# The order of steps in the attention part of a decoder layer's last stage: a new table of places

## The chip, the cores and the metric

One core of one Trainium2 chip runs the whole kernel. The metric is the device time of one execution in microseconds; the median of several runs is compared.

## The reference, cut to what matters

The kernel computes one pre-norm decoder layer on x (8, 512, 256): causal self-attention with 16 heads, cross-attention, and a last stage of a small attention and a mixture of experts. Only that last stage matters here:

```python
nx = _rmsnorm(X, g1)                       # X is layernorm(x)
Q = (nx @ Wq.T).reshape(B, S, H, dk).transpose(0, 2, 1, 3)   # H = 4, dk = 64
Kc, Vc = nx @ Wkc.T, nx @ Wvc.T            # one key and one value head
scores = jnp.einsum('bhsd,btd->bhst', Q, Kc) * scale
out = jnp.einsum('bhst,btd->bhsd', jax.nn.softmax(scores, axis=-1), Vc)
X = X + out.transpose(0, 2, 1, 3).reshape(B, S, d) @ Wo.T
nx = _rmsnorm(X, g2)
rw = jax.nn.softmax(xf @ Wr.T + expert_bias, axis=-1)        # xf: nx in rows
topw, topi = jax.lax.top_k(rw, 2)          # 2 of 8 experts, weights by softmax
shared = _swiglu(xf, sW1, sW2, sW3)
# specialist: the two chosen experts' swiglu of xf, weighted
return X + (shared + specialist)
```

## The kernel before

The kernel has three stages behind one another: self-attention, cross-attention, and `moe_block`, which is `moe_attention` and then `moe_experts`. `moe_attention` is the part in question. It takes the 8 batches of 512 rows one after the other, each batch being 4 tiles of 128 rows, and does the small attention, the router, the shared expert, and the scatter of the rows to the experts' regions in DRAM. Products are made in float16 with each operand split in a high and a low part, three matmuls for one.

Each engine has its own program. In it several generators (threads) each go over the batches, and every step of a thread begins with `yield at(engine, step, b, i)`, which gives a number: batch b times `TURN` (46.0) plus the place of that step in the table `PLACE`. `side_by_side` (line 130) always lets that thread go on whose next step has the smallest number. The numbers are used for nothing else: they order instructions when the program is built, and on the chip semaphores alone say when a step may run. A thread's own steps keep their order whatever their numbers. So an engine works on three or four batches at a time: one in the front, one in the scores, one behind.

The steps, in the order of a batch's way:

- N1 (VectorE, statistics, L1904 to L1911), NP1 (GpSimd, the scales), NP2 (GpSimd, L1930, centering), N4 (ScalarE L1939 the high half, VectorE L1945 the low half, `h_n_lo`).
- XT (TensorE transposes `h_n_hi`, then `h_n_lo`, into `pf`, L83; VectorE copies, L2420), QK and V (TensorE, L2162, L2139; ScalarE the high parts, VectorE the low).
- MX 0 to 7 (TensorE, L2178: score tiles into the two banks `pf`; VectorE takes each bank's maximum, L2434, into `f_NM`; each MX waits for the maxima of the MX before it), NM (transpose of the maxima; SP sends them to the row MR, L2695).
- S 0 to 7 (TensorE, L2198: scores with the maxima taken off, into two banks `pS`; ScalarE exponentials, L2350, into `f_PR`), AV 0 to 7 (TensorE, L2211), AD 0 to 3 (GpSimd, L2600: sums of pairs of exponentials), PU 0 to 3 (TensorE, L2221: row sums), PC (ScalarE copies the first pair's values).
- NORM 0 and 1 (ScalarE: Ln and Exp of the sums, L2363, L2365; VectorE multiplies, L2442, L2446), YS (ScalarE L2369, GpSimd L2606: high and low half), WO 0 and 1 (TensorE, L2247; VectorE, L2451).
- F1 (ScalarE squares, L2376), NP3 (GpSimd), F3 (ScalarE L2381, VectorE L2531, N2's halves), XR (GpSimd, L2618), FT 0 and 1 (TensorE transposes, VectorE copies L2537), RT (router, TensorE L2139; VectorE `f_L`, L2460), H1, H3 (TensorE L2255 into `pb`; tanh on ScalarE, products on VectorE L2543, L2549, low half on GpSimd L2622), O (TensorE L2298, VectorE L2556).
- R1, R2, R3, RK (the router's small steps, almost all on VectorE), SC 0 to 3 (GpSimd: two indirect DMAs each, L2633), SPLIT (ScalarE L120, VectorE L126: the experts' weights into high and low, two a turn), TB (20 small steps of VectorE behind batch 5).

Between steps of one engine there is no reordering: whatever stands behind a waiting step on its engine waits too.

Of the kernel before, what the change touches and what calls it, by code (L numbers as in the profile page):

```python
# [11 lines left out]
ACT = mybir.ActivationFunctionType  # L12
# [18 lines left out]
class Names:  # L31
# [5 lines left out]
    def sb(self, name, shape, dt):  # L37
        return self.mem.enter_context(self.nc.sbuf_tensor(f"{self.prefix}_{name}", shape, dt))
# [1815 lines left out]
class MoeHead:  # L1854
# [58 lines left out]
    def scales(self, eng, b):  # L1913
# [8 lines left out]
        eng.wait_ge(self.s_m2, b + 1)  # L1922
        eng.tensor_scalar(self.m3[:, :], self.m2[:, :], RMS_EPS, None, ALU.add).then_inc(self.s_m3, 1)
        eng.wait_ge(self.s_m3, b + 1)
# [21 lines left out]
                                     in1=self.n16[0][:, t, :], op0=ALU.mult, op1=ALU.subtract).then_inc(self.s_nlo, 1)  # L1946


RMS_EPS = 1e-6


def moe_block(nc, keep, mem, k, x_res, out_dram, d, B, head):
    NE = 9
    ER = NE - 1
    n2 = max(1, B // 4)
    groups = [Group(nc, 0, 0, B - n2, ER), Group(nc, 1, B - n2, n2, ER)]

# [16 lines left out]

    shared["back"] = nc.dram_tensor("back", [2 * P * (B * TT + sum(g.tiles for g in groups)), C], F32, kind="Internal").ap()
    tables = shared["tables"] = Tables(names, groups, shared, ER)
    shared["rows"] = Rows(names, groups, tables, shared["sent"], shared["zero_rows"], head.xr, ER)
    with ExitStack() as inner:
        moe_attention(nc, keep, inner, k, x_res, d, B, groups, shared, head)
    with ExitStack() as inner:  # L1980
        moe_experts(nc, keep, inner, k, x_res, out_dram, B, groups, shared)


def moe_attention(nc, keep, mem, k, x_res, d, B, groups, shared, head):
# [61 lines left out]
    RK = sb("RK", [P, TT, ER], F32)  # L2046
# [30 lines left out]
    def group_end(b):  # L2077
# [4 lines left out]

    TURN = 46.0
    PLACE = {
# [6 lines left out]
        ("ACT", "S"): (60.41, 63.24, 68.15, 73.53, 77.11, 81.3, 83.76, 84.97), ("ACT", "PC"): (78.08,), ("ACT", "NORM"): (84.83, 97.35),  # L2093
        ("ACT", "YS"): (91.66, 103.51), ("ACT", "F1"): (116.25,), ("ACT", "F3"): (119.92,), ("ACT", "H1"): (139.86, 149.38),
        ("ACT", "H3"): (153.12, 159.41), ("ACT", "R1"): (151.56,), ("ACT", "R3"): (171.64,), ("ACT", "SPLIT"): (20.41, -8.45),
        ("DVE", "N1"): (-41.2,), ("DVE", "N4"): (-0,), ("DVE", "XT"): (2.76, 3.53), ("DVE", "QK"): (7.89, 9.94, 13.41),
        ("DVE", "MX"): (14.59, 20.72, 28.45, 31.39, 34.22, 36.5, 39.09, 42.33), ("DVE", "NORM"): (89.36, 100.31), ("DVE", "WO"): (108.57, 116.24),
        ("DVE", "F3"): (125.36,), ("DVE", "FT"): (129.22, 130.01), ("DVE", "RT"): (140.31,), ("DVE", "H1"): (142.74, 149.38),
        ("DVE", "H3"): (150.16, 154.24), ("DVE", "O"): (169.19, 169.2), ("DVE", "R1"): (151.56,), ("DVE", "R2"): (163.06,),
        ("DVE", "R3"): (173.38,), ("DVE", "RK"): (173.39,), ("DVE", "SPLIT"): (51.71, 39.16),  # L2100
        ("POOL", "NP1"): (-39.46,), ("POOL", "NP2"): (-1.73,), ("POOL", "YS"): (92.69, 104.14), ("POOL", "NP3"): (119.92,),
        ("POOL", "XR"): (126.36,), ("POOL", "H3"): (161.47, 161.47), ("POOL", "SC"): (186.73, 193.66, 199.55, 200.69),
        ("POOL", "AD"): (69.51, 76.23, 90.5, 90.5),
        ("SP", "MR"): (51.29,),
# [28 lines left out]
    def tensor_program(eng):  # L2133
# [9 lines left out]
        def front(b):  # L2143
            for h in range(2):
                yield at("PE", "XT", b, h)
                eng.wait_ge((s_nhi, s_nlo)[h], TT * (b + 1))
                if h == 0:
                    after(eng, s_ne, b)
                else:
                    after(eng, s_red, 16 * b)  # L2150
                turned(eng, pf[h], n16[h], k).then_inc(s_xt, 1)
            for c in range(3):
                yield at("PE", "QK", b, c)
                if c < 2:
# [12 lines left out]
            narrow(pf[1], [z[:, :, P:P + D] for z in w["wkv"]], xT, D).then_inc(s_v, 1)
# [417 lines left out]
    def gpsimd_program(eng):  # L2585
# [503 lines left out]
```

## Time and profile before

| | us |
|---|---|
| median of 3 runs | 1910.51 |
| lowest and highest run | 1899.76, 1911.28 |
| span of the profiled execution | 1903.9 |
| TensorE busy in it | 1742.9 |
| VectorE busy | 1403.2 |
| ScalarE busy | 1177.5 |
| GpSimd busy | 1099.9 |

The span runs from the first to the last instruction of the profiled execution. `moe_attention` lies from about 1285 us to about 1681 us of it. A row of the timeline gives the start, the duration, the engine, the line, the operation with its output and inputs by the program's names, and in square brackets the idle time before it with what ended it.

### The profile page before, as it was taken

The numbers are of one execution on the slowest core, as the hardware profiler recorded it, in microseconds if no ns is written. First come the engines' busy times: TensorE is split into PE (matmuls) and PEld (weight loads), VectorE is DVE, ScalarE is ACT, GpSimd is POOL, SyncE is SP. The second block draws the span as 40 slices with busy tenths as digits, with TensorE's granted clock in tenths as the row PEclk, the third lists the DMA queues.
The fourth block names the chain that finished last, engine by engine and source line by source line (L and its number), as shares of the span: only waits on it lengthen the run. The fifth ranks groups of instructions, "written<-read, shape, count | busy, mean of one in ns | idle before, by whom it ended". The sixth has DMA issues, their size and how long they took to land. (4 is left out here: it accounts for less than half of the span.)

```text
span 1903.9 us, 46707 instructions
## 1 busy us (share of the span) xinstructions
PE 1742.9 (92%) x16915; PEld 993.3 (52%) x16915; DVE 1403.2 (74%) x3433; ACT 1177.5 (62%) x2285; POOL 1099.9 (58%) x1102
## 2 busy tenths in 40 slices
PE   6999999999999999987999999987998999799994
PEld 4667666776667676753333333322333434356663
DVE  5877676766667676647788888866799897867677
ACT  2766565655556565536788888883666666445552
POOL 3677665666666566654444443123667776657665
PEclk8999999999999999989999999997999999899997
DMA  6433333222323333143222233201001111234465
GB/s 197 114 69 68 68 68 68 66 56 60 71 64 68 69 79 68 46 86 67 61 58 57 52 67 57 51 11 40 23 24 48 48 51 35 70 87 141 117 214 203
DMA packets 102546, 141.38 MB, mean 74 GB/s; under 512 B 16400, under 2 KB 66352, under 8 KB 102320
## 3 DMA queue, kind: packets, MB, share of 16 engines
q1 hardware_dynamic: 95408, 119.44, 26.4%
q0 software_dynamic: 6912, 18.95, 2.8%
q8 instruction: 139, 2.28, 0.5%
q14 instruction: 87, 0.71, 0.1%
HBM read 53.77 MB, written 33.90 MB: 46 GB/s over the span
## 5 line engine op out<-in xcount | busy, mean ns | idle before, releaser
L827 POOL TENSOR_TENSOR a_P_lo<-a_PR,a_P_hi 128x384 f16<-128x384 f32 (+1 forms) x384 | 379.3, 1003 | 271.0 <-ACT a_PR L636 125.3
L1477 DVE TENSOR_REDUCE x_NM<-x_pm 128x1 f32<-128x512 f32 x512 | 321.4, 683 | 70.6 <-PE x_pm L1214 67.8
L745 DVE CUSTOM_DVE_ANT_0 a_pm<-a_pm,a_causal 128x128 f32<-128x128 f32 (+3 forms) x512 | 243.1, 511 | 134.2 <-PE a_pm L516 130.2
L1397 ACT ACTIVATE x_PR<-x_pS 128x512 f32<-128x512 f32 x512 | 283.6, 595 | 65.5 <-PE x_pS L1230 60.6
L636 ACT ACTIVATE a_PR<-a_pS 128x384 f32<-128x384 f32 (+1 forms) x384 | 202.2, 527 | 150.7 <-PE a_pS L540 146.0
L639 ACT ACTIVATE a_P_hi<-a_pS 128x384 f16<-128x384 f32 (+1 forms) x384 | 203.4, 530 | 26.7 <-PE a_pa L559 26.6
L516 PE MATMUL a_pm<-a_KA,a_QA 128*128 128x128 f16 (+3 forms) x512 | 124.9, 304 | 40.7 <-issue 20.7
L1242 PE MATMUL x_pa<-x_PR,x_V 128*32 128x256 f32 x2048 | 159.6, 394 | 0.1
L538 PE MATMUL a_pS<-a_QA,a_KA 128*128 128x512 f16 (+3 forms) x512 | 152.8, 302 | 2.4 <-ACT a_P_hi L639 1.7
L539 PE MATMUL a_pS<-a_QB,a_KB 128*128 128x512 f16 (+3 forms) x512 | 148.2, 302 | 0.0
L557 PE MATMUL a_pa<-a_V_hi,a_P_hi 128*128 128x65 f16 x1280 | 135.8, 194 | 0.9 <-POOL a_P_lo L827 0.8
L558 PE MATMUL a_pa<-a_V_lo,a_P_hi 128*128 128x64 f16 x1280 | 135.8, 192 | 0.0
L559 PE MATMUL a_pa<-a_V_hi,a_P_lo 128*128 128x65 f16 x1280 | 134.9, 193 | 0.0
L557 PEld LDWEIGHTS a_pa<-a_V_hi,a_P_hi 128*128 128x128 f16 x1280 | 117.7, 97 | 14.6 <-POOL a_P_lo L827 2.8
L558 PEld LDWEIGHTS a_pa<-a_V_lo,a_P_hi 128*128 128x128 f16 x1280 | 117.1, 98 | 7.1
L559 PEld LDWEIGHTS a_pa<-a_V_hi,a_P_lo 128*128 128x128 f16 x1280 | 117.3, 97 | 0.0
L2804 PE MATMUL e_pH<-m_w_hi,e_xt 128*128 x320 | 108.7, 379 | 1.5 <-ACT e_xt L2856 1.3
L540 PE MATMUL a_pS<-mask_kq,idb 128*128 128x128 bf16 x512 | 106.3, 220 | 0.0
L2600 POOL TENSOR_TENSOR f_PR<-f_PR 128x1024 f32<-128x1024 f32 x32 | 79.1, 2479 | 41.5 <-PE f_pv L2211 28.8
L1558 POOL TENSOR_TENSOR x_res<-x_res,x_OT 128x256 f32<-128x256 f32 x32 | 23.6, 739 | 134.8 <-DVE x_OT L1486 134.8
L2434 DVE TENSOR_REDUCE f_NM<-f_pf 128x1 f32<-128x512 f32 x128 | 82.1, 682 | 24.8 <-PE f_pf L2178 24.1
L402 PE MATMUL a_pp<-a_xT_hi,first_keys 128*128 128x512 f16 x256 | 97.6, 381 | 2.6 <-DVE a_xT_lo L700 2.3
(418 smaller groups left out, 5063.1 us busy)
## 6 DMA issues: line engine op xcount, KB each, us to landing
a_QA<-a_nat_q_hi SPq DMA_DIRECT2D x128, 128.0 KB, 2.3
first_keys<-sent SPq DMA_DIRECT2D x80, 129.0 KB
a_KA<-a_nat_k_hi SPq DMA_DIRECT2D x64, 128.0 KB, 2.3
a_KA<-a_nat_k_lo SPq DMA_DIRECT2D x64, 128.0 KB, 2.4
a_QB<-a_nat_q_lo SPq DMA_DIRECT2D x64, 128.0 KB, 2.3
a_KB<-a_nat_k_hi SPq DMA_DIRECT2D x64, 128.0 KB, 2.3
e_ga<-back SPq DMA_DIRECT2D x16, 512.0 KB, 6.4
first_keys<-in_w SPq DMA_DIRECT2D x12, 512.0 KB, 3.8
```

The costliest lines, as they stand in the source:

```text
L538: eng.matmul(o, KA[:, par, side, pair, ks], QA[:, u % RQ, side, pair, qs], start=True, stop=False)
L539: eng.matmul(o, KB[:, par, side, pair, ks], QB[:, u % RQ, side, pair, qs], start=False, stop=False)
L557: eng.matmul(out, hi, V_hi[:, u % 2, kc, j, 0:D + 1], start=(kc == 0 and t == 0), stop=False, skip_group_check=True)
L558: eng.matmul(out[:, 0:D], hi, V_lo[:, u % 2, kc, j, :], start=False, stop=False, skip_group_check=True)
L559: m = eng.matmul(out, lo, V_hi[:, u % 2, kc, j, 0:D + 1], start=False, stop=(kc == t), skip_group_check=True)
L636: eng.activation(PR[:, m % RF, 0:n], pS[i % 2][:, 0:n], ACT.Exp, scale=SCALE).then_inc(s_e, 1)
L639: eng.activation(P16[0][:, m % RH, 0:n], pS[i % 2][:, 0:n], ACT.Exp, scale=SCALE).then_inc(s_eh, 1)
L745: eng.tensor_tensor_reduce(out=pm[i % 2][:, 0:n], in0=pm[i % 2][:, 0:n], in1=causal[:, T - n:T], scale=1.0, scalar=NEG, op0=ALU.add, op1=A ...
L827: eng.tensor_tensor(P16[1][:, m % RH, 0:n], PR[:, m % RF, 0:n], P16[0][:, m % RH, 0:n], ALU.subtract).then_inc(s_el, 1)
L1242: m = eng.matmul(pa[2 * D * j:2 * D * (j + 1), q], V[:, b % 2, kc, GH * g + j, :], PR[:, kc, j, q], start=(kc == 0 and half == 0), stop=(k ...
L1397: eng.activation(PR[:, kc, j, :], pS[i % 2][:, :], ACT.Exp, scale=SCALE).then_inc(s_e, 1)
L1477: eng.tensor_reduce(NM[:, v % 2, c:c + 1], ring_bank("max", v, n)[:, :], AX.X, ALU.max, negate=True).then_inc(s_red, 1)
```

## The change

The table of places is taken out of `moe_attention` and stands as `MOE_PLACE` ahead of it, with other numbers for nearly every step; the turn stays 46.0. The functions `at` and `at_split` read the new table. No step, wait, tile or instruction is added or taken away. Cut to the entries whose new order the prediction speaks of, and the functions:

```diff
+MOE_TURN = 46.0
+MOE_PLACE = {
+    ("PE", "XT"): (3.682, 3.391),
+    ("PE", "QK"): (5.632, 5.221, 9.594),
...
+    ("PE", "MX"): (12.741, 18.825, 22.718, 28.022, 30.23, 34.064, 35.861, 43.305),
+    ("PE", "NM"): (44.88,),
+    ("PE", "S"): (50.595, 62.187, 68.509, 74.071, 76.997, 80.726, 82.976, 87.727),
+    ("PE", "AV"): (68.748, 75.741, 74.179, 79.49, 85.663, 81.56, 90.141, 91.041),
+    ("PE", "PU"): (76.198, 81.61, 93.161, 91.138),
+    ("PE", "WO"): (110.523, 113.195),
+    ("PE", "FT"): (127.19, 128.673),
+    ("PE", "RT"): (136.35,),
+    ("PE", "H1"): (121.352, 141.949),
...
+    ("ACT", "N4"): (-1.357,),
...
+    ("ACT", "S"): (59.063, 64.019, 70.162, 71.748, 73.293, 76.277, 89.934, 91.159),
...
+    ("ACT", "NORM"): (80.794, 86.432),
...
+    ("ACT", "F3"): (113.585,),
...
+    ("DVE", "N1"): (-55.046,),
+    ("DVE", "N4"): (3.453,),
+    ("DVE", "XT"): (6.759, -11.481),
...
+    ("DVE", "MX"): (8.722, 23.295, 27.626, 29.276, 37.711, 31.607, 48.919, 47.418),
...
+    ("DVE", "F3"): (125.321,),
...
+    ("DVE", "RT"): (142.064,),
+    ("DVE", "H1"): (144.072, 154.368),
...
+    ("POOL", "NP3"): (115.392,),
...
+    ("POOL", "SC"): (180.659, 195.345, 195.63, 201.216),
+    ("POOL", "AD"): (82.841, 63.67, 87.706, 87.986),
...
-    TURN = 46.0
-    PLACE = {
-        ("PE", "XT"): (0, 0.01), ("PE", "QK"): (5.1, 5.11, 7.9), ("PE", "V"): (13.72,),
-        ("PE", "MX"): (14.58, 18.08, 20.72, 29.11, 31.41, 35.32, 37.99, 40.82), ("PE", "NM"): (44.96,),
-        ("PE", "S"): (51.29, 61.8, 65.06, 71.48, 77.1, 78.75, 81.31, 83.77), ("PE", "AV"): (66.29, 70.12, 76.22, 77.54, 82.48, 84.02, 84.57, 88.38),
-        ("PE", "PU"): (75.7, 79.67, 91.39, 93.33), ("PE", "WO"): (107.68, 110.95), ("PE", "FT"): (125.96, 129.51), ("PE", "RT"): (131.78,),
-        ("PE", "H1"): (134.28, 140.39), ("PE", "H3"): (145.48, 151.85), ("PE", "O"): (165.87, 165.88), ("PE", "RK"): (170.1,),
-        ("ACT", "N4"): (-1.73,), ("ACT", "QK"): (7.73, 9.93, 13.41), ("ACT", "V"): (13.72,), ("ACT", "NM"): (45.27,),
-        ("ACT", "S"): (60.41, 63.24, 68.15, 73.53, 77.11, 81.3, 83.76, 84.97), ("ACT", "PC"): (78.08,), ("ACT", "NORM"): (84.83, 97.35),
-        ("ACT", "YS"): (91.66, 103.51), ("ACT", "F1"): (116.25,), ("ACT", "F3"): (119.92,), ("ACT", "H1"): (139.86, 149.38),
...
-        ("DVE", "N1"): (-41.2,), ("DVE", "N4"): (-0,), ("DVE", "XT"): (2.76, 3.53), ("DVE", "QK"): (7.89, 9.94, 13.41),
-        ("DVE", "MX"): (14.59, 20.72, 28.45, 31.39, 34.22, 36.5, 39.09, 42.33), ("DVE", "NORM"): (89.36, 100.31), ("DVE", "WO"): (108.57, 116.24),
-        ("DVE", "F3"): (125.36,), ("DVE", "FT"): (129.22, 130.01), ("DVE", "RT"): (140.31,), ("DVE", "H1"): (142.74, 149.38),
...
-        ("POOL", "NP1"): (-39.46,), ("POOL", "NP2"): (-1.73,), ("POOL", "YS"): (92.69, 104.14), ("POOL", "NP3"): (119.92,),
-        ("POOL", "XR"): (126.36,), ("POOL", "H3"): (161.47, 161.47), ("POOL", "SC"): (186.73, 193.66, 199.55, 200.69),
-        ("POOL", "AD"): (69.51, 76.23, 90.5, 90.5),
...
-        return b * TURN + PLACE[engine, step][i]
+        return b * MOE_TURN + MOE_PLACE[engine, step][i]
```

## Rows read from the trace of the kernel before

**Rows 1.** The page's first part: busy us, share of the span, instructions.
```profile
PE 1742.9 (92%) x16915; PEld 993.3 (52%) x16915; DVE 1403.2 (74%) x3433; ACT 1177.5 (62%) x2285; POOL 1099.9 (58%) x1102
```

**Rows 2.** Stretches: length, busy us of each engine, granted clock, DMA share, GB/s.
```profile
1380.00:1430.00 50.00, 44.54 (x328) 19.20 (x327) 46.20 (x92) 32.79 (x61) 31.88 (x23) 0.97 0.08 23
...
1480.00:1530.00 50.00, 47.60 (x363) 20.66 (x361) 44.02 (x94) 33.16 (x66) 39.78 (x36) 1.00 0.21 68
...
1295.00:1305.00 10.00, 5.06 (x17) 1.07 (x13) 8.33 (x15) 3.52 (x8) 2.81 (x3) 0.71 0.23 57
...
1650.00:1660.00 10.00, 5.95 (x40) 4.31 (x40) 6.03 (x15) 2.78 (x11) 3.80 (x5) 0.66 0.35 108
```

**Rows 3.** Waits of TensorE, 1330 to 1640 us: total, times, longest.
```profile
PE f_pf L83 <- DVE h_n_lo L1945: 14.9, 6, 3.0
```

**Rows 4.** Timeline of TensorE, one steady turn: start, duration, what.
```profile
1486.39 0.39 PE L2178 MATMUL f_pf<-f_K_hi,f_Q_hi 64*128 64x512 f16 x2
...
1497.74 0.39 PE L2178 MATMUL f_pf<-f_K_hi,f_Q_hi 64*128 64x512 f16 x2
...
1499.92 0.39 PE L2198 MATMUL f_pS<-f_Q_hi,f_K_hi 64*128 64x512 f16 x2
...
1500.80 0.38 PE L2178 MATMUL f_pf<-f_K_hi,f_Q_hi 64*128 64x512 f16 x2
...
1505.81 0.38 PE L2178 MATMUL f_pf<-f_K_hi,f_Q_hi 64*128 64x512 f16 x2
...
1511.43 0.39 PE L2178 MATMUL f_pf<-f_K_hi,f_Q_hi 64*128 64x512 f16 x2
...
1518.39 0.62 PE L83 MATMUL f_pf<-id,h_n_lo 128*128 128x128 f16 x8 [2.40 <-DVE h_n_lo L1945]
...
1529.61 0.39 PE L2178 MATMUL f_pf<-f_K_hi,f_Q_hi 64*128 64x512 f16 x2
```

**Rows 5.** VectorE: line 1945 as a group (ns, min/median/max), then timeline rows.
```profile
L1945 DVE SCALAR_TENSOR_TENSOR h_n_lo<-first_queries,h_r,h_n_hi x24: 471/478/2580, 1277.6 to 1562.2; 128x256 f16<-128x256 f32 x24
...
1309.54 1.66 DVE L1945 SCALAR_TENSOR_TENSOR h_n_lo<-first_queries,h_r,h_n_hi 128x256 f16<-128x256 f32 x4
...
1513.67 4.66 DVE L1945 SCALAR_TENSOR_TENSOR h_n_lo<-first_queries,h_r,h_n_hi 128x256 f16<-128x256 f32 x4
...
1520.60 1.39 DVE L1904 BATCH_NORM_STATS2 h_st<-x_res 128x6 f32<-128x256 f32 x4
...
1522.44 0.17 DVE L1911 TENSOR_SCALAR h_ve<-h_mv 128x4 f32<-128x4 f32 x1
```

**Rows 6.** Timeline of GpSimd in the same turn.
```profile
1500.08 2.66 POOL L2600 TENSOR_TENSOR f_PR<-f_PR 128x1024 f32<-128x1024 f32 x1 [2.25 <-PE f_pv L2211]
...
1506.03 4.86 POOL L1930 TENSOR_SCALAR first_queries<-x_res,h_mv,h_rs 128x256 f32<-128x256 f32 x4 [0.17 <-issue]
1510.86 5.12 POOL L2600 TENSOR_TENSOR f_PR<-f_PR 128x1024 f32<-128x1024 f32 x2
```

**Rows 7.** VectorE beside scatters that GpSimd issues from 1638.5 to 1643.4.
```profile
1640.08 0.62 DVE L1803 TENSOR_TENSOR m_LE<-m_LE,m_DE 128x448 f32<-128x448 f32 x1
```

**Rows 8.** Timeline of VectorE: F3's low half and MX 4's maxima.
```profile
1499.64 3.77 DVE L2531 SCALAR_TENSOR_TENSOR m_N<-first_queries,f_r,m_N 128x256 f16<-128x256 f32 x4
1503.34 1.28 DVE L2434 TENSOR_REDUCE f_NM<-f_pf 128x1 f32<-128x512 f32 x2
```

**Rows 9.** Timeline of ScalarE: NORM 0 and N4.
```profile
1507.11 1.28 ACT L2363 ACT_TABLE_LOAD   x1
1508.40 0.60 ACT L2363 ACTIVATE f_RS<-f_pu 128x512 f32<-128x512 f32 x1
...
1511.80 1.70 ACT L1939 ACTIVATE h_n_hi<-first_queries,h_r 128x256 f16<-128x256 f32 x4
```

**Rows 10.** Waits of TensorE, 1255 to 1345 us (the part fills).
```profile
PE f_pf L2178 <- DVE f_NM L2434: 4.9, 9, 2.2
```

**Rows 11.** Waits of TensorE, 1600 to 1690 us (the part drains).
```profile
PE f_pb L2298 <- POOL f_H_lo L2622: 4.8, 2, 4.2
```

More of the change, by code:

```diff
@@ L1946, in normal_low @@
                                      in1=self.n16[0][:, t, :], op0=ALU.mult, op1=ALU.subtract).then_inc(self.s_nlo, 1)
+MOE_TURN = 46.0
+MOE_PLACE = {
+    ("PE", "XT"): (3.682, 3.391),
+    ("PE", "QK"): (5.632, 5.221, 9.594),
+    ("PE", "V"): (10.522,),
+    ("PE", "MX"): (12.741, 18.825, 22.718, 28.022, 30.23, 34.064, 35.861, 43.305),
[7 more added lines that the diff above has]
+    ("PE", "H1"): (121.352, 141.949),
+    ("PE", "H3"): (143.843, 150.377),
+    ("PE", "O"): (162.255, 160.926),
+    ("PE", "RK"): (173.487,),
+    ("ACT", "N4"): (-1.357,),
+    ("ACT", "QK"): (14.074, 4.928, 17.958),
+    ("ACT", "V"): (15.698,),
+    ("ACT", "NM"): (45.435,),
+    ("ACT", "S"): (59.063, 64.019, 70.162, 71.748, 73.293, 76.277, 89.934, 91.159),
+    ("ACT", "PC"): (75.098,),
+    ("ACT", "NORM"): (80.794, 86.432),
+    ("ACT", "YS"): (97.498, 108.753),
+    ("ACT", "F1"): (116.839,),
+    ("ACT", "F3"): (113.585,),
+    ("ACT", "H1"): (139.504, 144.255),
+    ("ACT", "H3"): (159.838, 151.258),
+    ("ACT", "R1"): (148.857,),
+    ("ACT", "R3"): (163.342,),
+    ("ACT", "SPLIT"): (22.646, -13.236),
+    ("DVE", "N1"): (-55.046,),
+    ("DVE", "N4"): (3.453,),
+    ("DVE", "XT"): (6.759, -11.481),
+    ("DVE", "QK"): (13.83, 16.179, 17.354),
+    ("DVE", "MX"): (8.722, 23.295, 27.626, 29.276, 37.711, 31.607, 48.919, 47.418),
+    ("DVE", "NORM"): (95.053, 107.561),
+    ("DVE", "WO"): (115.401, 107.859),
+    ("DVE", "F3"): (125.321,),
+    ("DVE", "FT"): (139.268, 138.917),
+    ("DVE", "RT"): (142.064,),
+    ("DVE", "H1"): (144.072, 154.368),
+    ("DVE", "H3"): (128.489, 156.749),
+    ("DVE", "O"): (166.927, 172.584),
+    ("DVE", "R1"): (160.96,),
+    ("DVE", "R2"): (165.302,),
+    ("DVE", "R3"): (178.725,),
+    ("DVE", "RK"): (177.999,),
+    ("DVE", "SPLIT"): (58.65, 51.757),
+    ("POOL", "NP1"): (-35.006,),
+    ("POOL", "NP2"): (-4.79,),
+    ("POOL", "YS"): (96.915, 107.949),
+    ("POOL", "NP3"): (115.392,),
+    ("POOL", "XR"): (132.16,),
+    ("POOL", "H3"): (163.19, 162.137),
+    ("POOL", "SC"): (180.659, 195.345, 195.63, 201.216),
+    ("POOL", "AD"): (82.841, 63.67, 87.706, 87.986),
+    ("SP", "MR"): (53.352,),
+}
@@ L2112, in at @@
         if step == "TB":
-            return b * TURN + PLACE["DVE", "RK"][0] + 0.1 + GAP * i
+            return b * MOE_TURN + MOE_PLACE["DVE", "RK"][0] + 0.1 + GAP * i
         if step in ("TL", "LD"):
-            return (groups[1].first - 1) * TURN + PLACE["DVE", "RK"][0] + GAP * Tables.STEPS + (0.01 if step == "TL" else 1.0)
-        return b * TURN + PLACE[engine, step][i]
+            return (groups[1].first - 1) * MOE_TURN + MOE_PLACE["DVE", "RK"][0] + GAP * Tables.STEPS + (0.01 if step == "TL" else 1.0)
+        return b * MOE_TURN + MOE_PLACE[engine, step][i]
     def at_split(engine, n):
@@ L2121, in at_split @@
         if n < SHARED - ATT:
-            return PLACE["PE", "MX"][0] + 6 * n + (1.3 if engine == "DVE" else 0)
+            return MOE_PLACE["PE", "MX"][0] + 6 * n + (1.3 if engine == "DVE" else 0)
         n -= SHARED - ATT
-        return (n // 2 + 1) * TURN + PLACE[engine, "SPLIT"][n % 2]
+        return (n // 2 + 1) * MOE_TURN + MOE_PLACE[engine, "SPLIT"][n % 2]
     def over(thread, first=0):
```

5 lines of the change are left out of this document (removed).

## The prediction

> **What bounds the kernel now.** I read first the page's span and busy times: TensorE works 92% of the 1903.9 us [rows 1]. Only the attention part of the last stage is touched, so I read the table of stretches next: in its steady part TensorE is busy 44.5 to 47.6 of every 50 us and VectorE 44 to 46 [rows 2]. Two engines are nearly full there, so an order that frees one can run into the other. The stretch where the part fills and the one where it drains have TensorE at 5 to 6 of 10 us [rows 2].
>
> Then the list of TensorE's waits over the six steady turns. One wait matters: the transpose of the low half (XT 1) waits for VectorE's `normal_low` (N4), 14.9 us in 6 waits [rows 3]; the answer's other six rows are 1.7 us and less. The timeline of TensorE gives the turn: first score tile for the maxima (MX 0) at 1486.39 and again at 1529.61, so 43.2 us, of which 2.4 is that wait and 40.8 is work [rows 4]. The most that a better order can return in the steady part is therefore some 15 to 20 us, 0.8 to 1% of the kernel.
>
> **What the change does.** No instruction is added or removed. `side_by_side` always issues the thread whose next step has the smallest place, so the numbers count only through the order they give on each queue. I sorted the steps of a steady turn by that rule, with the old numbers and with the new. What differs, engine by engine:
>
> TensorE: AV 6, RT and PU 3 now stand between MX 7 and XT 1; S 0 of the new batch stands ahead of QK 0; MX 5 stands right behind AV 3 (it stood four steps later, behind S 6); S 3, AV 1 and AV 2 stand behind MX 3. VectorE: the statistics N1 of a later batch move from behind XT and H1 to ahead of RT, H1 and XT. ScalarE: NORM 0 moves ahead of S 6, N4 ahead of S 7, F3 ahead of S 3. GpSimd: the scatter SC 0 moves ahead of YS 0, SC 2 ahead of YS 1, NP3 ahead of AD 0. SP's order does not change.
>
> **Step 1, the wait that goes.** Between MX 7's end (1511.8) and XT 1 TensorE had 4.2 us of work (until 1518.4 less 2.4): H1, AV 7, NM, PU 2, XT 0. AV 6, RT and PU 3 add about 2.7 us, so XT 1 is reached 6.9 us behind MX 7. VectorE's N4 ended 6.5 us behind MX 7 [rows 4, 5]. Even with N4 as slow as now, the 2.4 us wait is covered: minus 14.9 us over six turns.
>
> How long will N4 be? Its four instructions took 1.66 us together in batch 1, and 4.66 in the steady turn; of single ones the least is 471 ns and the most 2580 [rows 5]. The slow one starts at 1513.7 and GpSimd's addition AD 3 ends at 1516.0; the fast ones come after [rows 5, 6]. So an instruction of this kind waits for the end of GpSimd's running one. In the new order AD 3 starts some 1.7 us behind MX 7 (it waits for the exponential of S 7) and SC 0, not YS 0, follows it. A product of two SBUF tiles took 0.62 us in the middle of such scatters [rows 7], so the rest of N4 runs free and ends 5.7 us behind MX 7.
> By the Trainium skill, page "SBUF — State Buffer", section "Who interferes with whom", a VectorE instruction with two SBUF inputs and a GpSimd instruction that reads SBUF exclude each other, whoever starts first, for the whole instruction. A reading in which the two only slow each other by a ratio (4.66 to 1.66) would end N4 0.8 us later; step 2 would be 0.8 us dearer in each of five turns, the sum 4 us more. The trace's 2580 beside 471 ns agrees with the page.
>
> **Step 2, statistics ahead of RT and XT.** N1 takes 2.0 us (1520.60 to 1522.61) [rows 5]. TensorE's second H1 needs the logits, which now stand behind it: N4's end 5.7, plus 2.0, plus 0.2, is 7.9 behind MX 7; TensorE is there at 7.4. A wait of 0.5, with the hop between engines 0.6. QK 0 needs both copies XT on VectorE: 5.7 + 2.0 + 0.6 (RT) + 0.6 (H1) + 1.3 = 10.2, while TensorE comes there at 10.3, covered by H1 and S 0. Bounds: nothing, and all of N1, 2.0. I take 0.6, in five turns (the last has no statistics left): plus 3.0 us.
>
> **Step 3, MX 5 behind AV 3.** MX 5 writes the banks whose maxima of MX 4 VectorE must first have taken, and on VectorE those stand behind F3. In the old turn TensorE took, start to start, 2.18 us for an MX, a PU and an AV (0.3, 0.9 and 1.0) and 0.88 for an S [rows 4]; the new row MX 3, S 3, AV 1, AV 2, PU 0, MX 4, S 4, AV 3 sums to 6.1, with the hops between forms 6.4 us. VectorE: MX 3 until 1.7, the O step until 2.3, then F3, whose four instructions took 3.77 us where GpSimd's AD 1 (2.66 us) ran [rows 6, 8]. In the new order AD 0 stands behind NP3 and overlaps the beginning of F3, and AD 1 starts at about 3.7 behind AV 2 and the exponential of S 3, ending at 6.1 to 6.4. F3 ends at about 6.8, the maxima (1.28) at 8.0. So TensorE waits from 6.4 to 8.0. Old: VectorE was just as late, but MX 5 came at 1505.81, after the maxima's end at 1504.6 [rows 4, 8], so nothing was seen. If F3's instructions slipped in ahead of AD 1, it would end at 3.9 and the wait is nothing; the other bound is 2.0. I take 1.5, six times: plus 9.0 us. This is the step that I trust least.
>
> **Step 4, NORM 0 ahead of S 6.** Two table loads (1.28 each) and two activations (0.60 each) [rows 9], 3.8 us, now stand between the exponentials of S 5 and S 6. From S 5's end the latter is done at 1.2 + 3.8 + 1.1 = 6.1; TensorE needs it for S 7, which it reaches after FT 0, RK, PU 1, MX 6, FT 1, S 6, AV 4, AV 5, 5.6 us. The first bank is free at 5.6, the second at 6.1: a wait of 0.3, seven times, plus 2.1. Bounds nothing and 1.0. S 7's exponential behind N4 (1.70 [rows 9]) is covered: AV 7 comes 3.3 us behind MX 7, the exponential ends at 1.7.
>
> **Edits taken as nothing:** S 0 ahead of QK 0 (the row of maxima has had AV 7, PU 2, PU 3, XT and H1 to travel); SC 2 ahead of YS 1 (WO 0 stands one S later, and GpSimd gets its statistics earlier); if that cover is gone WO 0 waits one scatter pair, 2.4 us.
>
> **Fill and drain.** VectorE now makes the statistics before the first XT copies, plus 2.0 us on TensorE's first QK; it wins back about 1 because the first weight split stands earlier, so that less than the 4.9 us of waits for maxima remain [rows 10]. Drain: the longest wait is for H's low half, 4.8 us [rows 11], behind the same number of scatters in either order; WO 0 and O 0 come one step early against it: plus 1.
>
> **Sum.** -14.9 + 3.0 + 9.0 + 2.1 + 1 + 1 = +1.2 us on the span of 1903.9. The median of the runs, 1910.5, lies 6.6 above that span, and I keep the distance: 1912.
>
> **Rivals.**
> A, the waits of steps 2 to 4 do not appear. For it: they are each small and two lean on hops; against it: VectorE has only some 4 us free in a turn and TensorE's idle 2.4 is part of what let it keep up [rows 2]. Then 1910.5 - 14.9 = 1896; with the fill's waits gone too, 1891. Chance 0.22, a quarter of it below minus 1%.
> B, slower: ScalarE's N4 now stands ahead of S 7's exponential and needs GpSimd's NP2, 4.86 us [rows 6], behind XR and so behind F3. From MX 3, F3's end 6.8 + 2.4 + 4.9 + gaps is 14.3, ScalarE is there at 15.3: a slack of 1.0. Once F3 is later than that, every us goes to S 7, AV 7, AD 3 and through AD 3 to N4. From F3 4 us late it costs 3 a turn: 1911 + 18 = 1929. For it: the same engines already wait for each other; against it: nothing in the rows makes F3 that late. With steps 2 to 4 at their upper bounds (12 + 10 + 7, fill and drain 4, less 14.9) it is 1929 too. Chance 0.15.
> C, the order is new but TensorE's idle time is only moved, or the granted clock (0.97 in one of the two steady stretches, 1.00 in the other [rows 2], about 1.5 us in 50) falls more or less often: 1905 to 1916, chance 0.05.
> My forecast, the trade: chance 0.58, own range 1903 to 1920.
>
> **Numbers.** About 1% is what a measurement of this kernel can tell from no change (19 us): faster 0.06 (a quarter of A), slower 0.12 (most of B), same 0.82. The range takes A's 1896 and B's 1929 nearly in: 1897 to 1928.
>
> **What would show it.** In the new profile: TensorE's wait for `h_n_lo` gone (step 1); a wait of the second H1 for `f_L` (step 2); a wait of L2178's line for `f_NM` of 1 to 2 us, six times (step 3); of L2198's line for `f_PR` (step 4); first QK about 2 us later against the stage's start. Wrong if the time per turn is not within 1 us of 43.2, if `h_n_lo` is still waited for, or if MX 5 does not wait.

## The result, and the profile after

The changed kernel took 1894.4 us (median of 9 runs), the kernel before 1907.5 us (9 runs): a ratio of 0.9947, 95% interval 0.9926 to 0.9968 (the ratio is not the quotient of the two medians, which is 0.9932). By the medians that is 13 us, more than half a per cent, and 1894.4 lies outside the range of 1897 to 1928. Measured once more beside four other kernels, the ratio was 0.9953 (0.9934 to 0.9973). By the bound of 1% it counts as no change, but its sign is sure, and it is not the forecast's.

The profiled execution has a span of 1889.8 us against 1903.9. The page's first part, against [rows 1]:

```profile
PE 1736.3 (92%) x16915; PEld 991.7 (52%) x16915; DVE 1380.7 (73%) x3433; ACT 1177.9 (62%) x2285; POOL 1097.3 (58%) x1102
```

The counts of instructions are the same. TensorE is busy 6.6 us less and VectorE 22.5 us less, with the very same instructions; the prediction expected neither.

**Where the 14 us are.** The stage's first transpose of batch 0 stood at 1285.4 before and stands at 1283.2 now (nothing of the change lies ahead of it). From there to the experts' first transpose it was 396.4 us and is 385.0. The first score tiles of the eight batches divide this: the fill, up to batch 2, is 69.2 us instead of 70.0, the five turns from batch 2 to batch 7 are 210.9 instead of 218.6, the drain is 104.9 instead of 107.8. So 11.4 of the 14.1 us lie in the stage; 2.2 ahead of it and 0.6 behind it are where nothing was changed. Over all the profiles of this document the stage begins between 1279.0 and 1290.4 us, although nothing ahead of it differs, so the length of the stage says more than the span of a profile. In a second profile of the changed kernel (experiment 6) the stage takes 384.9 us.

Waiting is the smaller part of the 11.4 us. The stage as a whole, before and after (length, busy us of PE, PEld, DVE, ACT and POOL, granted clock, DMA share, GB/s):

```profile
1285.40:1681.80 396.40, 354.14 (x2474) 150.40 (x2475) 325.86 (x683) 224.78 (x440) 262.31 (x228) 0.94 0.14 43
```

```profile
1283.20:1668.20 385.00, 344.94 (x2474) 149.32 (x2475) 303.44 (x683) 225.21 (x440) 259.36 (x229) 0.96 0.14 45
```

TensorE idles 42.3 us before and 40.0 after; the other 9.2 us are the same instructions done in less busy time. The records have TensorE at the lower of its clock's two levels (1.2 instead of 2.4 GHz) for 51 us of the stage before and for 31 us after. The drain alone, before and after:

```profile
1573.98:1681.80 107.82, 92.44 (x644) 42.67 (x644) 83.09 (x207) 53.71 (x111) 69.28 (x55) 0.92 0.17 55
```

```profile
1563.29:1668.20 104.91, 89.34 (x644) 41.50 (x644) 77.98 (x210) 53.06 (x110) 68.88 (x54) 0.97 0.17 55
```

TensorE's waits from 1330 to 1640 us now, against [rows 3]:

```profile
PE f_pf L2218 <- DVE f_NM L2474: 5.3, 12, 0.9
PE f_pb L2295 <- DVE f_L L2500: 4.5, 4, 1.6
PE f_pv L2287 <- POOL f_YT_lo L2646: 4.2, 2, 2.5
...
PE f_pf L83 <- DVE h_n_lo L1945: 1.4, 1, 1.4
```

The wait for `h_n_lo` fell from 14.9 us in 6 to 1.4 us in one. The one left is in the fill. In the steady turns two small ones came: MX 5 for the maxima, and the second H1 for the logits; a single one of 1.7 us (PU for GpSimd's sum) stands in the first of them. The 4.2 us of WO 0 belong to the last two batches. One turn as TensorE sees it, against [rows 4] (lines are 40 higher than before):

```profile
1479.53 0.39 PE L2218 MATMUL f_pf<-f_K_hi,f_Q_hi 64*128 64x512 f16 x2
...
1495.59 0.39 PE L2218 MATMUL f_pf<-f_K_hi,f_Q_hi 64*128 64x512 f16 x1 [0.62 <-DVE f_NM L2474]
1496.18 0.39 PE L2218 MATMUL f_pf<-f_K_hi,f_Q_hi 64*128 64x512 f16 x1 [0.21 <-DVE f_NM L2474]
...
1503.89 0.59 PE L2218 MATMUL f_pf<-f_K_hi,f_Q_hi 64*128 64x512 f16 x2
...
1510.72 0.61 PE L83 MATMUL f_pf<-id,h_n_lo 128*128 128x128 f16 x8
1512.37 0.39 PE L2295 MATMUL f_pb<-f_fT_hi,m_w_hi 128*128 128x512 f16 x1 [1.04 <-DVE f_L L2500]
```

MX 5 waits 0.62 and 0.21, and the second H1 waits 1.04: 1.9 us a turn where one wait of 2.4 stood. The turn takes 42.5 us (before 43.2). The five turns are 41.6, 43.0, 42.5, 42.5 and 41.3 us; before they were 42.1, 43.4, 45.5, 43.2 and 44.4.

The clock and the work, both kernels, over the five turns, in the same columns. Before:

```profile
1355.00:1574.00 219.00, 204.49 (x1505) 86.98 (x1505) 195.59 (x383) 143.77 (x279) 159.08 (x124) 0.98 0.12 38
```

After:

```profile
1352.00:1563.00 211.00, 199.81 (x1503) 87.38 (x1503) 177.48 (x380) 143.77 (x277) 155.17 (x124) 1.00 0.12 41
```

Of the 8.0 us between them TensorE's idle time gives 3.3 (14.5 to 11.2) and its busy time 4.7. The granted clock was 0.98 and is 1.00: the records of before hold two stretches of 3.4 us at the lower level in these turns, each of which makes up to 1.7 us of work late (half of 3.4, an estimate), 3.4 us in all. Here is one of them, first the wait that stands at its beginning, then the stretches:

```profile
1473.87 1.03 PE L83 MATMUL f_pf<-id,h_n_lo 128*128 128x128 f16 x8 [2.51 <-DVE h_n_lo L1945]
```

```profile
1473.00:1477.00 4.00, 3.13 (x14) 1.21 (x15) 3.93 (x12) 0.15 (x1) 1.98 (x2) 0.57 0.19 66
1477.00:1481.00 4.00, 4.00 (x22) 1.69 (x22) 3.93 (x10) 3.13 (x5) 2.51 (x4) 1.00 0.20 19
```

After the change no such stretch stands between 1315 and 1648 us.

**VectorE's missing 18 us.** Groups of VectorE's instructions in the same five turns: operation, shapes, count, busy us, mean ns, idle. Before:

```profile
L1945 DVE SCALAR_TENSOR_TENSOR h_n_lo<-first_queries,h_r,h_n_hi 128x256 f16<-128x256 f32 x16 | 18.6, 1223 | 0.0
...
L2501 DVE TENSOR_TENSOR f_A<-m_hot 128x32 bf16<-128x32 f32 x4 | 5.7, 1428 | 0.1
L2505 DVE TENSOR_SCALAR f_R<-f_G 128x4 f32<-128x4 f32 x4 | 5.4, 1342 | 0.0
...
L2497 DVE TENSOR_TENSOR m_hot<-m_iota,f_IF 128x64 f32<-128x64 f32 x4 | 4.0, 1001 | 0.0
```

After:

```profile
L1945 DVE SCALAR_TENSOR_TENSOR h_n_lo<-first_queries,h_r,h_n_hi 128x256 f16<-128x256 f32 x16 | 15.0, 998 | 0.0
...
L2537 DVE TENSOR_TENSOR m_hot<-m_iota,f_IF 128x64 f32<-128x64 f32 x4 | 0.9, 220 | 0.0
L2541 DVE TENSOR_TENSOR f_A<-m_hot 128x32 bf16<-128x32 f32 x4 | 0.8, 191 | 0.1
...
L2545 DVE TENSOR_SCALAR f_R<-f_G 128x4 f32<-128x4 f32 x4 | 0.6, 152 | 0.0
```

Three tiny steps of the routing, of 128x4 to 128x64 elements, had taken 15.1 us in four batches. Nine of the twelve took 1.0 us or more; each of these nine began while an elementwise operation of GpSimd ran and ended with it. The other three took 0.20 to 0.22 us. Here is one of the nine in the timeline of before:

```profile
1504.54 1.35 DVE L2505 TENSOR_SCALAR f_R<-f_G 128x4 f32<-128x4 f32 x1
```

It ends at 1505.89; the addition of GpSimd that began at 1503.50 and took 2.36 us ends at 1505.86. In the new order the three steps fall between GpSimd's operations, or in the last 0.1 us of one, and take 2.3 us; with N4's 3.6 (and 0.9 for the like rows of `h_X`) that is most of the 18 us (F3's 2.0 us more, 15.1 + 3.8 before and 17.0 + 3.9 now, and shorter steps elsewhere about make up the rest). So a VectorE that reads as busy was partly one that was held up, and [rows 2] don't tell the two apart.

The other rows that the prediction named. VectorE and GpSimd around F3 and N4, against [rows 5, 6, 8]:

```profile
1491.02 3.91 DVE L2571 SCALAR_TENSOR_TENSOR m_N<-first_queries,f_r,m_N 128x256 f16<-128x256 f32 x4
1494.85 2.47 DVE L2474 TENSOR_REDUCE f_NM<-f_pf 128x1 f32<-128x512 f32 x4
...
1506.14 3.76 DVE L1945 SCALAR_TENSOR_TENSOR h_n_lo<-first_queries,h_r,h_n_hi 128x256 f16<-128x256 f32 x4
1509.83 1.39 DVE L1904 BATCH_NORM_STATS2 h_st<-x_res 128x6 f32<-128x256 f32 x4
...
1512.13 0.18 DVE L2500 SCALAR_TENSOR_TENSOR f_L<-f_pb,h_bias 128x32 f32<-128x32 f32 x1
```

```profile
1492.00 2.64 POOL L2640 TENSOR_TENSOR f_PR<-f_PR 128x1024 f32<-128x1024 f32 x1 [0.64 <-PE f_pv L2251]
...
1505.87 2.56 POOL L2640 TENSOR_TENSOR f_PR<-f_PR 128x1024 f32<-128x1024 f32 x1 [1.15 <-ACT f_PR L2390]
1508.60 1.12 POOL L2673 DMA_INDIRECT sent<-m_N,m_sent_at  x1 [0.17 <-issue]
```

N4 begins 0.3 us behind AD 3; its first instruction takes 2.58 us, to just behind that addition's end at 1508.43, and the other three take 0.47 each beside the scatter SC 0. In F3 three instructions (0.63, 0.47, 0.47) are through or under way when AD 1 begins at 1492.00, and the fourth takes 2.57.

### The profile page after: what moved, and what is told of

Read it like the earlier page. It is cut to its first block and busy times, and to the rows that moved or that the text cites. A ratio compares the mean times of both kernels' runs of the same rounds, so it can differ in the third digit from the quotient of the medians.

```text
span 1889.8 us, 46712 instructions
## 1 busy us (share of the span) xinstructions
PE 1736.3 (92%) x16915; PEld 991.7 (52%) x16915; DVE 1380.7 (73%) x3433; ACT 1177.9 (62%) x2285; POOL 1097.3 (58%) x1102
## 5 line engine op out<-in xcount | busy, mean ns | idle before, releaser
L2390 ACT ACTIVATE f_PR<-f_pS 128x512 f32<-128x512 f32 x128 | 69.1, 591 | 61.7 <-PE f_pS L2238 61.3
```

## The experiments

Every kernel here computes all of the reference; the two with a filler only add matmuls that nothing reads. Each was timed beside the kernel before.

**1. Is it the wait, or what follows it?** The kernel before, with TensorE kept busy while it waits for N4:

```diff
-                eng.wait_ge((s_nhi, s_nlo)[h], TT * (b + 1))
                 if h == 0:
+                    eng.wait_ge(s_nhi, TT * (b + 1))
...
                 else:
                     after(eng, s_red, 16 * b)
+                    if b >= 2:
+                        wo = w["wo"][0]
+                        stay_busy(eng, pf[1][:, :], wo[:, 0, 0:P], wo.rearrange("p k c -> p (k c)"), 9)
+                    eng.wait_ge(s_nlo, TT * (b + 1))
```

> The kernel before, with 9 extra matmuls of 128x512 (0.22 us each) ahead of TensorE's wait for the low half, from batch 2 on, into the bank that the transpose then overwrites; every order is the old one. The wait itself stays as long. Theory K (part of the gain is the clock: the old kernel's three half-clock stretches in the steady part each begin beside this wait, and the new kernel has none): those stretches vanish, each gives back 1.7 us, minus 5 us against before, and TensorE's granted clock reads 1.00 from 1350 to 1640. Theory W (only the waits count, the stretches fall at random): no difference to before, within 2 us.

Ratio 0.9982 (0.9966 to 0.9998). Its clock over the five turns:

```profile
1355.00:1570.00 215.00, 209.35 (x1532) 88.81 (x1529) 197.48 (x381) 141.48 (x276) 161.83 (x126) 1.00 0.12 41
```

No stretch at the lower clock is left between 1310 and 1645 us, where the kernel before has three. The filler takes about as long as the idle time it fills and computes nothing used, and yet the stage took 393.4 us against 396.4. So the idle 2 to 3 us cost more than themselves: filling them is worth some 3 us, less than the 5 expected. The two turns that had held a stretch fell from 42.1 to 40.8 and from 45.5 to 44.4 us; of the other three one kept its length and two grew, by 0.2 and 1.1.

One profile with three stretches and one with none could be chance. The mean granted clock of the whole kernel in every run says that it is not: 0.970 over the 12 runs with the filler, 0.965 over the 23 runs of the kernel before beside them. The changed kernel has 0.968 in both its sets of 9 runs. Its distance to the kernel before, 0.003 to 0.004 of 1900 us, is 6 to 8 us of full clock; this estimate is an upper bound of what the clock gave it, since a clock granted while TensorE waits returns nothing (the filler raised the mean by 0.005 and gave 3 us).

**2. Does TensorE's order alone carry the gain?** The old table with TensorE's column new (cut to one of its rows):

```diff
-    ("PE", "MX"): (14.58, 18.08, 20.72, 29.11, 31.41, 35.32, 37.99, 40.82),
+    ("PE", "MX"): (12.741, 18.825, 22.718, 28.022, 30.23, 34.064, 35.861, 43.305),
...  (all rows of "PE" new, all others old)
```

In the first version the row ("SP", "MR") stayed at the new 53.352, in the second it was the old 51.29.

> The old table with TensorE's new places alone. Theory 1 (the gain comes from TensorE's order: PU 3, AV 6 and RT fill the wait for the low half, and the new orders of the other engines cost more than they bring): the wait for h_n_lo is gone, MX 5 waits 0.8 us in each of six turns, the wait of the second H1 for f_L is gone since the statistics stand behind XT again; minus 14 to minus 18 us against before. Theory 2 (the four tables only work together): S 7's exponential and the additions come late, new waits for f_PR or f_NM of over 2 us a turn, no gain or a loss.

> As pe_new_only, but SP's place for the row of maxima (MR) goes back to the old 51.29 with the rest; in pe_new_only it had stayed at the new 53.352, behind the old places of the two weight loads (51.71), so that SP sent MR only behind the loads. Theory S (that one swap on SP cost pe_new_only its 10 us wait of S for the DMA of f_MR in each turn): the wait for f_MR is gone and the 60 us with it. What is left then tells TensorE's order alone: if the gain is TensorE's (theory 1), minus 12 to minus 18 us against before; if the other columns are needed with it (theory 2), within 4 us of before or slower.

1.0348 (1.0323 to 1.0373), and 1.0069 (1.0048 to 1.009). The first kernel's longest waits, from 1330 to 1640:

```profile
PE f_pS L2281 <- DMA f_MR<-f_NMT: 48.5, 5, 10.1
PE f_pf L2261 <- DVE f_NM L2517: 13.4, 28, 1.7
```

and the second's:

```profile
PE f_pf L2262 <- DVE f_NM L2518: 15.7, 30, 1.7
PE f_pb L2382 <- POOL f_H_lo L2706: 8.0, 4, 2.5
```

48.5 us of the first came from one number: at 53.352, among the old places of SP's weight transfers, the small transfer MR stands behind them, and S 0 waits for it. The first thus says little of TensorE's order. The second says it: beside the other engines' old rows TensorE's new ones make the kernel slower.

**3. Which column can be put back?** The changed table with one engine's rows old again: TensorE's, ScalarE's, GpSimd's, and VectorE's (with SP's MR).

> The changed kernel with TensorE's old places alone. Theory 1: TensorE's wait for h_n_lo comes back (1.5 to 2.5 us in each of six turns), with half-clock stretches beside it; the other columns bring nothing of their own, so the time is that of before or up to 5 us slower. Theory 2 (VectorE's, ScalarE's and GpSimd's orders carry the gain): 5 us or more faster than before.

> The changed kernel with ScalarE's old places alone. Step 4 of the prediction took NORM 0 and N4 ahead of S 6 and S 7 as a cost of 0.3 us a turn and as no gain; by it the time is that of the changed kernel or up to 2 us faster. Theory 2: S 0's exponential stands behind QK 0, QK 1 and V again while TensorE already wants the banks, and the second H1's tanh behind QK: 1 us or more a turn, 6 us or more slower than the changed kernel.

> The changed kernel with GpSimd's old places alone (SC 0 behind YS 0, SC 2 behind YS 1, NP3 behind AD 0). If SC 0's move frees N4 (its second instruction no longer waits for YS 0), N4 is 0.9 us longer again in each turn and the second H1's wait for f_L grows by as much: 4 to 6 us slower than the changed kernel. Rival: H's low half behind SC 2 and SC 3 makes O 0 wait 1.8 us a turn, 7 to 10 us slower. If neither: within 2 us.

> The changed kernel with VectorE's old places, and SP's old place for MR, which belongs to them. Two of VectorE's edits cost in the changed kernel (N1 ahead of RT and XT). Theory 2 (columns fit only together): TensorE's MX and second H1 wait for maxima and logits that stand elsewhere, 1 to 4 us a turn, so as slow as before or slower. Theory 1: 3 us or more faster than the changed kernel, since N1 goes back.

| rows put back | ratio | 95% interval |
|---|---|---|
| TensorE | 1.0140 | 1.0119 to 1.0162 |
| ScalarE | 1.0000 | 0.9976 to 1.0024 |
| GpSimd | 0.9999 | 0.9975 to 1.0023 |
| VectorE and MR | 1.0021 | 0.9997 to 1.0045 |

Every column put back costs the whole gain or more, so the gain can't be shared out over engines; it is the fit of the four. The two first waits of ScalarE's, GpSimd's and VectorE's case, in this order:

```profile
PE f_pf L2235 <- DVE f_NM L2491: 7.8, 12, 1.1
PE f_pb L2312 <- DVE f_L L2517: 7.3, 4, 2.3
```

```profile
PE f_pf L2228 <- DVE f_NM L2484: 8.8, 20, 0.8
PE f_pb L2305 <- DVE f_L L2510: 5.7, 4, 1.4
```

```profile
PE f_pf L2239 <- DVE f_NM L2495: 10.2, 22, 0.9
PE f_pv L2308 <- POOL f_YT_lo L2667: 10.1, 4, 2.9
```

With ScalarE's or GpSimd's rows old these are the places of the changed kernel, the waits longer in total (7.8 and 8.8 us against 5.3, 7.3 and 5.7 against 4.5). Their clock stayed the changed kernel's, 1.00 over five turns and 0.968 over all 12 runs each: what they lost is waiting, in the five turns (TensorE idle 17.6 and 15.3 us against 10.8) and in the drain (111.7 and 109.6 us against 104.9). GpSimd's case also tries the lock on N4: with YS 0 behind AD 3 again one more instruction of N4 takes 1.38 us in place of 0.47, and the second H1 waits longer, 5.7 us in all. The loss, some 10 us, is larger than the 4 to 6 expected from that alone.

With VectorE's rows old WO 0 waits for GpSimd in the steady turns, 2.9 us in three of them. Beside each of these three waits stands a 3.4 us stretch at the lower clock, and the turns are 48.4, 48.4 and 46.6 us. With TensorE's rows old the clock stayed up over five turns:

```profile
1380.00:1617.00 237.00, 214.30 (x1573) 89.72 (x1569) 167.94 (x408) 147.88 (x287) 160.93 (x130) 1.00 0.11 37
```

TensorE idles 22.7 us here, twice as long as in the changed kernel's five turns, but in pieces of at most 1.2 us, and the clock never fell. Ahead of this window, from 1346 to 1375 us, the same kernel has waits of 2.39, 2.39 and 3.35 us, and a stretch of 3.4 us at the lower clock beside two of the three.

**4. The three places that the prediction priced.** Each change is one number in the changed table:

```diff
-    ("PE", "MX"): (12.741, 18.825, 22.718, 28.022, 30.23, 34.064, 35.861, 43.305),
+    ("PE", "MX"): (12.741, 18.825, 22.718, 28.022, 30.23, 35.0, 35.861, 43.305),
-    ("DVE", "N1"): (-55.046,),
+    ("DVE", "N1"): (-39.0,),
-    ("POOL", "SC"): (180.659, 195.345, 195.63, 201.216),
+    ("POOL", "SC"): (180.659, 195.345, 200.0, 201.216),
```

The first row is "MX 5 later", the second "N1 later", the third "SC 2 later".

> The changed kernel with MX 5 one step later on TensorE, behind S 5 (0.95 us of work), nothing else. Step 3 of the prediction holds that MX 5 waits for the maxima behind F3 (0.8 us a turn in the changed kernel's trace, six turns): the wait is gone, minus 3 to minus 5 us against the changed kernel. Rival: VectorE sets the turn, so the wait only moves to MX 6 or MX 7 and the time stays within 1 us.

> The changed kernel with the statistics N1 behind XT on VectorE again. Step 2 holds that they cost the second H1's wait for f_L (1.0 to 1.6 us in four turns) and the first QK 2.0 us: minus 4 to minus 6 us against the changed kernel if nothing else is late. Rival: GpSimd's scales NP1 then start 2.6 us later and push SC 1, SC 2 and YS 1, so that WO 0 waits for f_YT_lo some 1 us in each turn: no gain or up to plus 3 us.

> The changed kernel with GpSimd's scatter SC 2 behind YS 1, as in the old order, nothing else. In the changed kernel WO 0 waits for f_YT_lo 1.7 and 2.5 us in the drain (batches 6 and 7). If SC 2 is the cause, both waits shrink by about 2 us and the stage's drain by 2 to 4 us; if H's low half, behind all four scatters, sets the drain's end, the wait moves to O 0 (f_H_lo) and the time is that of the changed kernel within 1 us.

MX 5 later: 0.9920 (0.9896 to 0.9943). MX 5's wait is gone, and the second H1 takes half of it back (1.02 to 2.17 us instead of 0.83 to 1.59). N1 later: 0.9980 (0.9962 to 0.9997). H1's wait is gone, but GpSimd's NP1, which needs those statistics, is late, and YS 1 and WO 0 behind it, as the expectation's rival had it, but dearer (the stage took 393.1 us, 8 more than the changed kernel's):

```profile
1487.90 0.37 PE L2290 MATMUL f_pv<-h_wo_hi,f_YT_hi 128*128 128x256 f16 x1 [2.72 <-POOL f_YT_lo L2649]
```

```profile
1487.00:1494.00 7.00, 6.10 (x28) 3.45 (x30) 2.83 (x5) 2.40 (x3) 4.97 (x5) 0.51 0.16 57
```

2.7 us of waiting, then 7 us at the lower clock: this turn took 46.8 us. SC 2 later: 0.9948 (0.9932 to 0.9965), as the changed kernel. WO 0's 4.2 us went, and O 0 waited instead (`f_H_lo` in the drain 7.9 us, longest 4.5, against 3.1 and 1.9), because H's low half stands behind the same scatters.

**5. Together, and GpSimd arranged anew.** All three at once; then, with the first two, another order on GpSimd:

```diff
-    ("POOL", "SC"): (180.659, 195.345, 195.63, 201.216),
-    ("POOL", "AD"): (82.841, 63.67, 87.706, 87.986),
+    ("POOL", "SC"): (180.659, 193.0, 200.0, 221.5),
+    ("POOL", "AD"): (82.841, 84.0, 87.706, 87.986),
```

> The changed kernel with MX 5 behind S 5, N1 behind XT on VectorE, and SC 2 behind YS 1. Taken singly, MX 5 gave 3 to 5 us and N1 lost 5 because YS 1 came late behind NP1, SC 1 and SC 2 (WO 0 waited 2.7 us a turn). With YS 1 ahead of SC 2 that wait should be under 0.5 us and the second H1's wait for f_L gone: turns of 40.5 to 41 us instead of 42.5, minus 8 to minus 11 us against the changed kernel, minus 18 to minus 22 against before. Rival: VectorE and GpSimd are full, and new waits of over 1 us a turn take the place of those removed: less than 4 us below the changed kernel.

> The changed kernel with MX 5 behind S 5, N1 behind XT, and on GpSimd SC 1 ahead of NP1, SC 2 behind YS 1, SC 3 between AD 0 and AD 1 (where GpSimd stood idle 2.3 us a turn in three_mended). In three_mended the only wait left in its last turns was O 0's for H's low half (1.8 us), which stood behind SC 2 and SC 3. If GpSimd's order is the cause, turns fall from 42.3 to 40.2 us and the drain by 2 us: minus 6 to minus 9 us against three_mended, minus 22 to minus 26 against before. Rival: AD 1 or YS 1 come late in place of it (waits of TensorE for f_PR or f_YT_lo over 1 us a turn), gain under 3 us.

The three: 0.9910 (0.9887 to 0.9933), one turn of 40.0 us without any wait, the three behind it 42.3 with O 0 waiting 1.8 us for `f_H_lo`. That is no clear step beyond MX 5 later alone (0.9920), which is the outcome of the expectation's rival and not the 18 to 22 us of its first theory. The other order: 1.0075 (1.005 to 1.0101), its last three turns about 47.9 us. ScalarE's row shows why:

```profile
1499.73 1.70 ACT L2427 ACTIVATE m_N<-first_queries,f_r 128x256 f16<-128x256 f32 x4 [7.78 <-DMA sent<-m_N,m_sent_at]
```

F3 writes a tile that the last scatter of two batches before must have read. That scatter now stood behind AD 0; ScalarE idled 7.8 us, and the exponential of S 3 behind it cost TensorE 4.6 to 4.9 us in each of four turns, each time with a stretch of 6.8 us at the lower clock. I had not asked who waits for a scatter to land.

**6. The best version once more, and its wait filled.** The changed kernel, MX 5 later, MX 5 and SC 2 later, and MX 5 later with seven matmuls of no use ahead of the second H1's wait:

```diff
                 if c == 1:
+                    if 1 <= b < 6:
+                        wo = w["wo"][0]
+                        stay_busy(eng, pS[0][:, :], wo[:, 0, 0:P], wo.rearrange("p k c -> p (k c)"), 7)
                     eng.wait_ge(s_log, b + 1)
```

> The changed kernel once more, as the yardstick of this set. By every theory 0.994 to 0.996 of the kernel before, a profiled span of 1890 to 1898 us.

> The changed table with MX 5 put back behind S 4's successors (place 35.0), measured again. If the gain over the changed kernel is real (MX 5's wait gone, 0.8 us in each of six turns, a part of it taken back by the second H1): 0.990 to 0.993, below the changed kernel's of the same set. If the first measurement was chance: 0.9945.

> The changed table with MX 5 later and the scatter SC 2 behind YS 1 (N1 stays ahead). Theory 'the three single mends add up': WO 0's wait in the drain goes too, 0.990. Theory 'the scatters only move H's low half': the wait stands at O 0 in its place (f_H_lo, 2 us a turn) or H1's wait for f_L takes up the time; 0.991 to 0.994.

> The changed table with MX 5 later, and in five turns seven matmuls of 128x512 (1.5 us at full clock) that compute nothing used, ahead of the second H1's wait for the logits (1.7 to 2.2 us). Theory K (a single wait of some 2 us leads to a half-clock stretch in some turns): the wait falls to 0.2 to 0.7 us, no half-clock stretch between 1350 and 1620, turns of 41.5 to 42, ratio 0.001 below that of MX 5 later, 0.990 to 0.992. Theory W (the waits alone count): the turns are as before or 0.1 longer, the stretch at half clock may come as before, ratio equal or up to 0.001 higher.

| kernel | ratio | 95% interval |
|---|---|---|
| changed | 0.9953 | 0.9934 to 0.9973 |
| MX 5 later | 0.9919 | 0.9896 to 0.9943 |
| MX 5 and SC 2 later | 0.9932 | 0.9907 to 0.9956 |
| MX 5 later, filled | 0.9923 | 0.9893 to 0.9952 |

MX 5 later repeats its 0.992, in both measurements some 0.003 below the changed kernel; the intervals still touch. In its second profile the five turns take 207.3 us, the changed kernel's 210.9. The whole stage takes 382.5 and 382.2 us in its two profiles against 385.0 and 384.9, which is 2.6 us or 0.0014 of the kernel: less than the ratios say. With SC 2 later too, O 0 in the drain waits 4.5 us again. The filler settles nothing: it cut H1's wait to 1.0 and less and left the turns at 42.4, 42.0 and 42.0, lengthened the fifth from 40.0 to 41.5, where there was no wait to fill, and its partner had no stretch at the lower clock either. In the first profile of MX 5 later the longest of three such waits (2.17 us) had stood beside one, and that turn took 44.0 us; in the second profile a wait of 2.18 in the same place had none, and the turn took 42.4. So a wait of about 2 us is not always followed by one.

## Why the prediction was wrong, step by step

The forecast was a trade: one wait given up, three smaller ones taken, 1912 us. The trade took place; its price was put too high (steps 3 and 4), and the sum had no term for TensorE's own work, which got faster with the clock. By the steps:

- **Step 1** held: N4's wait went in the steady turns; of 14.9 us the 1.4 in the fill are left. The lock reading held too: N4 took 3.76 us, its first instruction up to the end of AD 3 and the rest free, which is what the Trainium skill, page "SBUF — State Buffer", section "Who interferes with whom", lets one expect.
- **Step 2** held in kind and was sized too low: 0.83 to 1.59 us in four turns, not 0.6 in five, 4.5 instead of 3.0 in all.
- **Step 3**, the one trusted least, is the wait whose term was most off: MX 5 waits about 0.8 us, not 1.5. Over six batches that is 5.3 us (the `f_NM` row) and not 9.0. F3 was as long as forecast (3.91 against 3.77), but started sooner behind MX 3, so that three of its four instructions were ahead of AD 1.
- **Step 4** did not appear: S 7 waited 0.02 us, not 0.3; 2.1 us too much.
- **Edits at nothing:** SC 2 ahead of YS 1 was covered in the steady turns. In the last two batches it cost 4.2 us at WO 0, but the waits for `f_H_lo` of [rows 11] fell from 4.8 us (two of them, 4.2 the longest, where the prediction has one of 4.8) to 3.1. Experiment 4 shows that the one is paid with the other.
- **Fill and drain** were put at plus 1 each and came out at minus 0.8 and minus 2.9. In the fill the first QK did wait 2.5 us (2.0 forecast), but of the waits for maxima [rows 10] MX 3's 2.18 fell to 0.39. TensorE's idle time rose there by 0.9 us, as forecast; that the fill got shorter is busy time, 1.7 us less. In the drain it idled as long as before (15.4 and 15.6 us), and its busy time fell by 3.1 us: one of two stretches at the lower clock, 10.2 us long, was gone. Which step of the new order did that is not shown; with the old order and the filler of experiment 1 the drain is 106.8 us, so some 1 us of the 2.9 may be a difference between executions.
- **What the sum left out** is the step that failed most. It took TensorE's 40.8 us of work in a turn as fixed, and so put faster work at nothing. Of the 7.7 us that the five turns lost, the waits make 3.5; the other 4.2 is work done faster: 3.4 us of clock, and some 0.2 us a turn (40.8 to 40.6) whose cause is not shown (with TensorE's order the same and GpSimd's rows old it was 41.2). With the fill's 1.7 and the drain's 3.1 us it is 9 of the stage's 11.4. The turn that the prediction read (43.2) was one without a stretch at the lower clock; the mean of the five was 43.7. Rival C named the clock, at 0.05; its 1.5 us for a stretch were near the 1.7 found, but it tied the stretches to no wait and left open whether they would come or go. I had the 2.4 us wait and the 0.97 of the granted clock side by side in [rows 2, 3] and did not set one beside the other in time.
- **Rival A** (no new waits, 1896) gave nearly the right time, and that was luck: the waits came, and the clock paid for them. Its statement that VectorE had only 4 us free a turn was wrong, since part of its busy time was being held up by GpSimd. **Rival B** did not occur. Experiment 5 shows its like through another door (a scatter that lands late, not NP2).

In numbers, over the five turns: -12.9 (N4's wait), +4.5 (H1), +4.4 (MX 5), +1.7 (one wait of PU) and -1.2 (WO 0's waits for `f_YT_lo`) make -3.5, and with the faster work, -4.2, -7.7. The fill's -0.8 and the drain's -2.9 make it the stage's -11.4.

What is shown: the long wait, when filled, takes the lower clock of the steady turns with it (experiment 1); no engine's order can be put back without losing the gain, and TensorE's alone brings none (2, 3); MX 5's place costs the changed kernel 2.6 us of the stage (4, 6). What is not shown: why TensorE stood less at the lower clock in the drain. What is only argued: that VectorE's 18 us of freed time are what kept the maxima early. No run took them away by themselves, since every kernel with VectorE's steps elsewhere also moved its waits.

## What to carry to other kernels

When one wait is traded for several, price the clock as well as the waiting: see whether the stretches of lower granted clock stand beside the long waits, and count up to half their length as part of the wait's price (three stretches of 3.4 us came to some 3 us here, when the filler took them away). Before calling an engine full, compare each instruction's mean with its minimum; a 128x4 step of 1.3 us here was idle time in disguise. And a table of places is one object: rows of one engine taken out of it cost the whole gain, so moves are best tried as single numbers in the finished table, each checked for who waits for a scatter or transfer to land.

## What the runs showed of the hardware that was not expected

- A VectorE instruction on 128x4 to 128x64 elements took 0.15 to 0.22 us by itself and 1.0 to 2.4 us where it began during an elementwise operation of GpSimd: it ended within 0.1 us of that operation's end. The prediction reckoned with this only in N4 and F3.
- Beside the scatters that GpSimd issues, N4's instructions took 0.47 us, as short as the least of [rows 5].
- The total of TensorE's idle time doesn't tell whether the clock falls: 22.7 us in 237 in pieces of up to 1.2 us left it at 1.00. The length of the single wait tells more. Over all 18 profiles, from 1330 to 1640 us, a stretch at the lower clock began during the wait or up to 1.6 us behind it for none of 80 waits of 1.0 to 1.7 us, for 3 of 30 of 1.7 to 1.95 us, for 14 of 29 of 2.0 to 2.8 us, and for all 15 of 2.9 us and more. Beside waits of 4.6 to 4.9 us it was 6.8 us long, four times in four.
